# Turning a list of single rows on TensorE instead of through memory, with some gathers and list work in another order

**Trace summary.** How to read it: one execution, slowest core, us unless ns; L and a number is a source line. 1 busy time by engine, 2 the same in 40 slices (tenths; PEclk the granted TensorE clock), 3 DMA queues, 4 the chain that set the end, 5 groups by cost and what they waited for, 6 DMA issues and landing times.

```text
span 4149.6 us, 60943 instructions
## 1 busy us (share of the span) xinstructions
PE 2992.4 (72%) x9533; PEld 1978.9 (48%) x9533; DVE 1399.7 (34%) x2788; ACT 508.4 (12%) x942; POOL 2929.5 (71%) x3079
## 2 busy tenths in 40 slices
PE   8997878777767677677666666666666666666669
PEld 3443655555544444444444444444444444444447
DVE  7885323222222222222223333233333333333332
ACT  3442001010000000000011111111111111111110
POOL 0676677777777777777777777777777777777740
PEclk9998999999888888888888887788888877888889
DMA  7899345566444444444443433433334333333326
GB/s 217 291 322 249 123 134 185 188 190 193 151 139 130 139 140 129 140 139 130 136 126 112 116 116 113 116 113 116 116 113 116 116 113 115 115 113 114 114 87 178
DMA packets 280682, 601.63 MB, mean 145 GB/s; under 512 B 91849, under 2 KB 156385, under 8 KB 268002
## 3 DMA queue, kind: packets, MB, share of 16 engines
q0 software_dynamic: 146688, 400.75, 33.4%
q1 hardware_dynamic: 117598, 186.55, 13.3%
q10 hardware_dynamic: 16004, 11.01, 0.9%
HBM read 460.02 MB, written 138.04 MB: 144 GB/s over the span
## 4 chain that ended last, share of the span: by engine, by line
POOL 50%; issue 21%; PE 18%; DMA 6%; DVE 4%; ACTq 1%; POOLq 0%; ACT 0%; DVEq 0%; SPq 0%
POOL messages L674 50%; PE ps_q L1527 8%; PE ps_sum L1613 6%; DMA messages<-table,rows_now 5%; PE ps_q L1812 2%; DVE table_out L1061 1%; DVE h_block L1296 1%; DMA messages<-table,edge_row 1%; ACTq L399 0%; DVE rows_now L1221 0%; DMA table<-table_out 0%; PE ps_q L1658 0%; PE ps_tr L1513 0%; DVE h_block L1302 0%; DVE carry L1304 0%
## 5 line engine op out<-in xcount | busy, mean ns | idle before, releaser
L674 POOL DMA_INDIRECT messages<-table,rows_now x2784 | 2667.1, 958 | 861.8 <-issue 823.9
L1613 PE MATMUL ps_sum<-messages,onehot 128*128 128x256 f32 x5984 | 1833.2, 462 | 1003.2 <-DMA messages<-table,rows_now 958.8
L1613 PEld LDWEIGHTS ps_sum<-messages,onehot 128*128 128x128 f32 x5984 | 1316.9, 229 | 1503.0 <-DMA messages<-table,rows_now 1109.5
L1527 PE MATMUL ps_q<-w_rel,x_t 128*128 128x512 f32 x1568 | 696.5, 597 | 0.6 <-ACT x_t L833 0.6
L1296 DVE TENSOR_TENSOR h_block<-ps_sum,carry 128x256 f32<-128x256 f32 x98 | 41.6, 425 | 1303.6 <-PE ps_sum L1613 1269.1
L1527 PEld LDWEIGHTS ps_q<-w_rel,x_t 128*128 128x128 f32 x1568 | 297.7, 193 | 337.4 <-issue 331.2
L1222 DVE TENSOR_TENSOR onehot<-ps_tr,edge_col 128x2048 f32<-128x2048 f32 x196 | 449.1, 2291 | 0.0
L1061 DVE TENSOR_TENSOR table_out<-ps_q,bias 128x512 f32<-128x512 f32 x392 | 268.2, 690 | 443.4 <-PE ps_q L1527 428.6
L848 ACT ACTIVATE table_out<-table_out 128x512 f32<-128x512 f32 x392 | 238.9, 626 | 752.5 <-DVE table_out L1061 416.1
L1302 DVE TENSOR_TENSOR h_block<-h_block,ps_sum 64x256 f32<-64x256 f32 x98 | 41.6, 424 | 652.9 <-PE ps_sum L1613 652.9
L674 POOL DMA_INDIRECT messages<-table,edge_row x208 | 197.6, 950 | 83.2 <-issue 61.9
(11 more groups left out here) (194 smaller groups left out, 1232.4 us busy)
## 6 DMA issues: line engine op xcount, KB each, us to landing
table<-table_out SPq DMA_DIRECT2D x96, 1024.0 KB, 4.7
carried<-table SPq DMA_DIRECT2D x4480, 1.0 KB
carried<-table ACTq DMA_DIRECT2D x4480, 1.0 KB
messages<-table,rows_now POOLq DMA_INDIRECT x2784
spilled_messages<-messages SPq DMA_DIRECT2D x24, 640.0 KB, 6.1
messages<-spilled_messages SPq DMA_DIRECT2D x120, 128.0 KB, 3.0
w_rel<-slice_weights_t SPq DMA_DIRECT2D x50, 256.0 KB, 3.7
slice_weights_t<-weights_t SPq DMA_DIRECT2D x49, 256.0 KB, 2.6
```

The lines of the kernel that those rows point to most:

```text
L674: pool.indirect_dma_start(out=target, out_offset=None, in_=table, in_offset=bass.IndirectOffsetOnAxis(ap=rows, axis=0)).then_inc(semaphore ...
L1527: last = mm(ps_q[c][:, :], x_t[:, slot, k * P:(k + 1) * P], w_rel[:, k, c * bank:(c + 1) * bank], start=(k == 0), stop=(k == 1))
L1613: last = mm(ps_sum[h][:, 0:dim], onehot[:, h, t, :], source, start=(t == 0), stop=(t == tiles[-1]))
```

**Starting point.**

| | kernel before |
|---|---|
| median of 3 runs, us | 4149.65 |
| profiled execution, us | 4151.78 |
| span in the profile, us | 4149.6 |
| PE busy, us (share) | 2992.4 (72%) |
| POOL busy, us (share) | 2929.5 (71%) |
| DVE busy, us (share) | 1399.7 (34%) |
| ACT busy, us (share) | 508.4 (12%) |
| chain that ended last | POOL 50%, issue 21%, PE 18%, DMA 6%, DVE 4% |
| mean granted TensorE clock | 0.867 |

**Task.**

```python
def _rgcn_layer(x, W, b, src, dst, edge_type, num_nodes):
    xt = jnp.einsum('ni,rio->rno', x, W)              # the table: 8 relations, 256 wide
    msg = jax.nn.relu(xt[edge_type, src] + b)         # one row of it for each edge
    return jax.ops.segment_sum(msg, dst, num_segments=num_nodes)

x = x + gnn(_layernorm(x))        # two such layers, W0 and W1
x = x + ffn(_layernorm(x))        # attention over 64 slices in 8 heads
```

**Patch.** The column list is copied by VectorE out of `edge_row`, turned by one transpose on TensorE into `ps_x`, and copied from there by VectorE into `rows_by_tile`; the store and the load are gone. GpSimd issues the four first gathers of half 1 and the twelve of `gather_kept(3)` ahead of its wait for the spills, and the four of half 0 behind it. VectorE's list work for part 1 (ranks 32 to 63) moves from the end of "urgent" to the head of "others".

```diff
@@ SyncE
             load_w(w1, [s_w1] * banks)
-            sp.wait_ge(s_sorted, 1)
-            last_columns = edge_row[:, 0:(iters - 1) * slots].rearrange("p (m s) -> p m s", s=slots)[:, :, slots - 1]
-            with nc.allow_non_contiguous_dma("a column of 4-byte rows, once"):
-                sp.dma_start(carried_rows.rearrange("m p -> p m"), last_columns).then_inc(s_rows_stored, 16)
-            sp.wait_ge(s_rows_stored, 16)
-            sp.dma_start(rows_by_tile[:, :], carried_rows).then_inc(s_rows_loaded, 16)
-            sp.wait_ge(s_rows_loaded, 16)
+            sp.wait_ge(s_rows_loaded, 1)
             sp.wait_ge(s_flag, 1)
@@ GpSimd
-            def gather_first(tiles, stored):
+            def gather_first(tiles, stored, halves=range(HALVES)):
                 for t in tiles:
-                    for h in range(HALVES):
+                    for h in halves:
                         first_gather(table1, stored, h, t)
@@
             pool.sem_inc(s_flag, 1)
+            gather_first(range(QUAD), stored, (1,))
+            gather_kept(3, stored)
             for r in range(RINGS):
                 pool.wait_ge(s_spilled[r], 16 * (QUAD * spilled_groups // RING_BATCH // RINGS))
-            gather_first(range(2), BLOCKS_BY_PART[0])
-            gather_first(range(2, 4), BLOCKS_BY_PART[1])
-            gather_kept(3, stored)
+            gather_first(range(QUAD), stored, (0,))
             wait_stored(BLOCKS_BY_PART[2])
@@ ScalarE
-                act.wait_ge(s_rows_loaded, 16)
+                act.wait_ge(s_rows_loaded, 1)
@@ VectorE
+        last_columns = spare[:, 2304:2304 + iters - 1]
...
             def wrap_first_iteration():
+                by_slot = edge_row[:, 0:(iters - 1) * slots].rearrange("p (m s) -> p m s", s=slots)
+                vec.tensor_copy(last_columns, by_slot[:, :, slots - 1])
                 vec.tensor_copy(edge_row[:, iters * slots:(iters + 1) * slots], edge_row[:, 0:slots])
@@
-                      *part_in_turn(0), *part_in_turn(1))
-            others = (rows_of_rest, columns_of_rest,
+                      *part_in_turn(0))
+            others = (*part_in_turn(1), rows_of_rest, columns_of_rest,
@@
             step(vec.tensor_copy(iota_ps, iota[:, :, :]))
+            dve.wait_ge(s_rows_turned, 1)
+            vec.tensor_copy(rows_by_tile[:, :], ps_x[0:iters - 1, 0:P]).then_inc(s_rows_loaded, 1)
             for h in range(HALVES):
                 prepare(h, 0, 0)
@@ TensorE
+            pe.wait_ge(s_sorted, 1)
+            transpose_into(ps_x[0:iters - 1, 0:P], last_columns).then_inc(s_rows_turned, 1)
+            pe.wait_ge(s_rows_loaded, 1)
             pe.wait_ge(s_flag, 1)
             general = pe.value_load(flag[0:1, 0:1], min_val=0, max_val=1)
```

More of the change, by code:

```diff
@@ L146, in build_program @@
         spill = nc.dram_tensor("spilled_messages", [spilled_groups * QUAD, P, dim], F32).ap()
-        carried_rows = nc.dram_tensor("carried_rows", [iters - 1, P], I32).ap()
         weights_dram = nc.dram_tensor("slice_weights_t", [blocks, P, inner], F32).ap()
@@ L272, in build_program @@
         s_x_again = sem("s_x_again")
-        s_rows_stored = sem("s_rows_stored")
+        s_rows_turned = sem("s_rows_turned")
         s_rows_loaded = sem("s_rows_loaded")
```

**Effect.** Run time went down by 0.55%.

The changed kernel takes 4130.71 us (median of 6 runs, 4127.03 to 4133.8) against 4150.77 us for the kernel before (median of 6 runs); the ratio is 0.9945, 95% interval 0.9935 to 0.9955. The gain is about 20 us. The profiled execution took 4127.03 us with a span of 4125.2 us, so it is the fastest of the six.

The account below looks back on a forecast made before the run. GpSimd was taken to bound nearly the whole kernel. Landing 11 us, earlier gathers 4 and less list work 2 summed to 17 us, taken from 4149.65 for about 4132 us, range 4124 to 4142 us.

Parts of the forecast that it names:

- The bound: From 440 us on GpSimd waits almost only for its own issue; bringing the loop's first gather (444.83 us) forward reaches the end.
- The landing: Before the loop, the gather issued at 393.31 us lands in 3 to 4 us instead of 14.78: about 11 us.
- Gathers ahead of the wait for spills: Before the loop, 16 gathers no longer stand behind the 5.99 us wait; about 2 us may return: 4 us counted.
- Less list work beside table blocks 9 to 11: During the table, GpSimd's stream may start 1 to 3 us earlier; 2 us counted.
- The way to a slower kernel: Later ranks and new wait stretch the table's end, say 10 us net, to 4160 us; chance of over 0.2% slower 0.04.
- the added turn: The added transpose and copies, about 1 us, fall where TensorE waits for landings anyway.
- The milder failure: Loads of the second layer's weights, not the word store, held the gathers; only some 5 us won; no separate chance.

**Why the prediction was right.**

4132 us was forecast, with 4124 to 4142; 4130.71 us was measured. The main cause of the measured outcome is the store of 6144 single words: it held the gathers that TensorE waits for. With the list turned on TensorE and all else as before the kernel took 4139.5 us against 4153.7, the last gather that TensorE waits for ahead of the loop landing in 2.77 us instead of 14.78; with the word store put back into the changed kernel, for nobody to wait for, it took 4150.83 us, that gather landing in 17.94 us; with as many bytes stored in 192-byte pieces in place of the words it took 4133.67 us, the gather again landing in 2.77 us.

- *The bound.* GpSimd was said to bound the kernel from the loop's first gather on, so that what is won ahead of it reaches the end. It does: the loop started 20.6 us earlier (444.83 to 424.22 us) and the median fell by 20.1 us. In the profiled executions the last gather came 24.6 us earlier (4004.28 to 3979.67); 1.4 of the further 4.0 us is the shorter wait at the layers' border, the rest is GpSimd's own busy time in the loop (2667.1 to 2664.3 us in 2784 gathers), and the changed kernel's profiled execution lies 3.7 us under its median.
- *The landing*, 11 us in the sum: 12.0 measured. The gather landed in 2.77 us, just under the 3 to 4 estimated. The prediction names no row for that estimate; gathers of the loop that stand on the chain of the kernel before landed in 2.65 to 2.81 us between 500 and 740 us.
- *Gathers ahead of the wait for spills*, 4 us, after 2 us given back to a wait for residual slots: the wait fell from 5.99 to 0.81 us, and 1.85 us came back, which nets 3.3; from GpSimd's first table gather to the gather that matters 4.0 us were won. In the four traced kernels with the new order this stretch is 275.2 to 275.4 us long, in the two with the old one 278.7 and 279.3. But the sum counted this as if it stood by itself. Alone, beside the word store, the new order brought nothing that shows (4153.1 us against 4153.7, ratio 0.999 to 1.001): in that trace the gather left 1.9 us earlier and still landed only 2.2 us ahead of the store's end. The term can count only once the store is gone; the change as a whole does both, so the total stood.
- *Less list work beside table blocks 9 to 11*, 2 us: 3.0 measured at GpSimd's first table gather. In the two other traced kernels with the old list order GpSimd was idle for 110.84 and 112.56 us ahead of this gather, in the two others with the new one for 108.52 and 108.35. The windows say why. From 90 to 120 us, first the kernel before with the waits of PE there (in total, times, longest), then the changed one, where PE has none (window, its length, busy time and instructions of PE, PEld, DVE, ACT, POOL, granted clock, DMA share, GB/s):

```profile
90.00:105.00 15.00, 13.53 (x35) 5.82 (x34) 13.65 (x47) 5.58 (x14) 0.00 (x0) 1.00 0.34 140
105.00:120.00 15.00, 13.52 (x35) 5.76 (x34) 13.43 (x46) 5.78 (x14) 4.73 (x5) 1.00 0.41 153
...
PE ps_tr L1513 <- DVE xn L1049: 3.0, 4, 1.2
```

```profile
90.00:105.00 15.00, 15.00 (x39) 6.61 (x38) 13.67 (x44) 5.97 (x16) 0.00 (x0) 1.00 0.34 140
105.00:120.00 15.00, 15.00 (x39) 6.52 (x38) 13.51 (x45) 6.50 (x16) 6.82 (x8) 1.00 0.59 203
```

  With three list pieces in a block VectorE held TensorE to 13.5 busy us of 15 (the 3.0 us of waits for `xn`); with two TensorE is busy throughout, in every one of the three traced kernels with the new list order. The table was done some 3 us earlier, and the pieces put off to its end cost it nothing that shows.
- *Not in the sum:* the 40 products took 1.2 us less. This need not be the change's doing: they took between 10.5 and 11.8 us in the six kernels traced, so this part of the gain may be luck.
- *The way to a slower kernel* was a table stretched by the later ranks and the new wait. It did not come: TensorE turned the list at 369.79 us in 0.27 us and began its first sums at 373.66 instead of 376.79 us, 3.70 us behind its last table product where it was 3.52: the added turn, said to fall into waits of TensorE, cost some 0.2 us there. *The milder failure*, that the weights of the second layer held the gathers, did not come either: they are loaded at the same place in the changed kernel, until about 387 us, and the gather issued at 386.28 us lands in 2.77 us.

The DMA engines' rows say how the store held the gathers. In 10 us in which only words and gathers were going out, a packet of the gather queue took 0.50 us and the queue moved 0.48 MB; in 10 us of the changed kernel it took 0.16 us and the queue moved 1.05 MB. GpSimd issued gathers at the same pace in both, one each 1.26 us, so beside the words they piled up until the store's end. The Trainium skill, "DMA: Bandwidth & Descriptors", section "Queues, rings and completion order", states that each engine takes turns between the queues that have work, a whole packet at a time. The longer packet time fits that in kind, since two queues then share every engine, though no run here shows the turns themselves. It does not fit in size: a packet of the word queue took 0.041 us there (0.840 x 10 x 16 / 3260), so one such packet ahead of each gather packet would make some 0.2 us of the 0.16 (an estimate from these rows), not 0.50. Why it is as much stays open.

**What to carry to other kernels.**

Here a DMA's cost to its neighbours went with its single words and not with its bytes: before a column of single words is sent through memory, look at what else is on the engines then, and turn it on an engine that is waiting anyway. Read a busy share beside the GB/s: busy engines that move little are a stretch to look into. And when several terms of a sum lie on one chain, ask which holds first: an earlier issue brought nothing that shows while a held queue set the landing.

**What the runs showed of the hardware.**

The store of 6144 words of 4 bytes took 24.3 to 29.0 us in three kernels, and 24 KB in pieces of 192 bytes took 7.1 us, issued behind the same weight loads. While only words and gathers were going out, a packet of the word queue took 0.041 to 0.045 us of an engine in these three (in the kernel before 3260 packets in 84.0% of 16 engines over 10 us), and a packet of the gathers beside it 0.50 to 0.64 us, where it took 0.15 to 0.16 us in the two kernels measured without words. The store's length was not steady (25.6 us in the kernel before, 24.3 us with the idle words, 29.0 us with GpSimd's new order alone), and in each case the gather that TensorE waited for landed within 3 us of its end.
